# Scoring and placing all four batch elements inside the expert stage, and gathers issued ahead of a copy

## The edit

The front of all four batch elements is taken out of attention's list and put into the expert stage: in the steps -2, -1, 2 and 4, of which the first two are new and stand ahead of the blocks. The rows of an element are sent in the step after its front. The places in on-chip memory and the semaphores that told the fronts in attention from the one in the expert stage go. On GpSimd, in the first layer, the gathers for the next step are issued ahead of the copy of the normalised rows, not behind it.

```diff
-BANKS_OF = {"ST": 2, "P": 1, "V": 1, "FT": 1, "FZ": 1}
-UNIT_KINDS = ("S", "MT", "OT", "FP", "FL", "FR")
-FRONT = [
-    (15, 2, "FT", 0, 0), (15, 4, "FT", 0, 1), (15, 8, "FP", 0, 0), (15, 10, "FT", 1, 0), (15, 12, "FT", 1, 1),
...
-    *((16, 69, "FD", b, t) for b in (1, 2) for t in range(8)),
-]
-PLACED_IN_ATTENTION = B - 1
+BANKS_OF = {"ST": 2, "P": 1, "V": 1}
+UNIT_KINDS = ("S", "MT", "OT")
...
+            FRONT_STEP = [-2, -1, 2, 4]
             A, BB, C = QUADS_OF, QUADS_OF + 1, QUADS_OF + 2
...
-            STEPS = range(QUAD + (C if linear else A))
+            STEPS = range(FRONT_STEP[0], QUAD + (C if linear else A))
...
-                return PLACED_IN_ATTENTION if n == 0 else None
+                return FRONT_STEP.index(n) if n in FRONT_STEP else None
 
             def front_at(n):
-                return [] if group_at(n) is None else range(QUADS_OF)
-
-            FIRST_LATE = PLACED_IN_ATTENTION * QUADS_OF
+                g = group_at(n)
+                return [] if g is None else range(g * QUADS_OF, (g + 1) * QUADS_OF)
...
                         nc.gpsimd.memset(vx[:, :, :, HD:VW], 1.0).then_inc(s["ones"], 1)
                         pool.wait_ge(s["ones"], 1)
+                        pool.wait_ge(s_fill, 16 * FILLS)
...
-                        for q in front_at(n):
-                            done(pool, "turned_zf", q)
-                            shift_rows(pool, FIRST_LATE + q)
+                        for m in front_at(n):
+                            done(pool, "turned_zf", m)
+                            shift_rows(pool, m)
                         if linear:
+                            for m in quads_at(n + 1, A):
+                                gather(m)
                             for m in quads_at(n, C):
                                 done(pool, "norm5", m)
                                 nc.gpsimd.tensor_copy(four(xn, m), zx[:, :, :]).then_inc(s["xn_kept"], 1)
-                            for m in quads_at(n + 1, A):
-                                gather(m)
```

More of the change, by code:

```diff
@@ L108 @@
 PROJECTIONS = [("P", qk, c) for qk in range(2) for c in range(2)]
-BANKS_OF = {"ST": 2, "P": 1, "V": 1, "FT": 1, "FZ": 1}
-UNIT_KINDS = ("S", "MT", "OT", "FP", "FL", "FR")
-FRONT = [
[5 rows of a table removed]
-    *((15, 43 + 3 * t, "FD", 0, t) for t in range(8)),
[3 rows of a table removed]
-    *((16, 69, "FD", b, t) for b in (1, 2) for t in range(8)),
-]
-PLACED_IN_ATTENTION = B - 1
+BANKS_OF = {"ST": 2, "P": 1, "V": 1}
+UNIT_KINDS = ("S", "MT", "OT")
 def schedule():
@@ L141, in schedule @@
             order.append((n + 3, "L", 0, 0))
-        for place_, (d, kind, x, y) in enumerate(STEP):
-            order += [(b, front_kind, i, 0) for step_, at, front_kind, b, i in FRONT if (step_, at) == (n, place_)]
+        for d, kind, x, y in STEP:
             if kind[0] == "P" and kind != "PV":
@@ L173 @@
 VALUES_BANK = {(it.n, it.x): it.eu for it in SCHEDULE if it.kind == "V"}
-FRONT_UNIT = {(it.n, it.kind): it.du for it in SCHEDULE if it.kind in ("FP", "FL", "FR")}
-FRONT_BANK = {(it.n, it.kind, it.x): it.eu for it in SCHEDULE if it.kind in ("FT", "FZ")}
 BEGUN = {n: 2 + max(it.eu for it in SCHEDULE if it.kind == "ST" and it.n == n) for n in range(GROUPS)}
@@ L375, in program @@
         part = sb("part", [P, 2, NT])
-        KINDS = 6 + PLACED_IN_ATTENTION
-        mvs, ves, sds = sb("mvs", [P, KINDS, 2, 4, 2]), sb("ves", [P, KINDS, 2, 4]), sb("sds", [P, KINDS, 2, 4])
+        mvs, ves, sds = sb("mvs", [P, 6, 2, 4, 2]), sb("ves", [P, 6, 2, 4]), sb("sds", [P, 6, 2, 4])
         each_block = dict.fromkeys(("x_turned", "xt_made", "gelu", "down", "y_made"), TOTAL)
@@ L383, in program @@
         late_quad = dict.fromkeys(("turned_f", "otf_ready", "f_product", "f_summed", "turned_zf", "htf_ready", "scored",
-                                   "centred"), QUADS_OF)
+                                   "centred"), QUAD)
         each_group = dict.fromkeys(("chosen", "ranked", "placed", "ex_ready"), GROUPS_OF)
-        each_group.update(ranked=1, unranked=1)
+        each_group.update(unranked=GROUPS_OF)
         each_place = {"up": TOTAL * UP_BANKS}
@@ L408, in each, with moments @@
             return column.rearrange("p (t a) -> p t a", a=1).to_broadcast([P, column.shape[-1], E])
-        def moments(dve, source, m, i, kept=None):
-            j = i if kept is None else kept
+        def moments(dve, source, m, i):
             for t in range(4):
@@ L415, in moments, with deviations, norm @@
             for t in range(4):
-                nc.vector.bn_aggr(mvs[:, j, m % 2, t, :], st6[:, t, :])
+                nc.vector.bn_aggr(mvs[:, i, m % 2, t, :], st6[:, t, :])
             dve.drain()
-            nc.vector.tensor_scalar(ves[:, j, m % 2, :], mvs[:, j, m % 2, :, 1], EPS, None, ALU.add).then_inc(s["var" + str(i)], 1)
-        def deviations(act, m, i, kept=None):
-            j = i if kept is None else kept
+            nc.vector.tensor_scalar(ves[:, i, m % 2, :], mvs[:, i, m % 2, :, 1], EPS, None, ALU.add).then_inc(s["var" + str(i)], 1)
+        def deviations(act, m, i):
             done(act, "var" + str(i), m)
-            nc.scalar.activation(sds[:, j, m % 2, :], ves[:, j, m % 2, :], ACT.Sqrt).then_inc(s["dev" + str(i)], 1)
-        def norm(dve, out_tile, in_tile, m, i, kept=None):
-            j = i if kept is None else kept
+            nc.scalar.activation(sds[:, i, m % 2, :], ves[:, i, m % 2, :], ACT.Sqrt).then_inc(s["dev" + str(i)], 1)
+        def norm(dve, out_tile, in_tile, m, i):
             done(dve, "dev" + str(i), m)
-            nc.vector.reciprocal(ves[:, j, m % 2, :], sds[:, j, m % 2, :])
+            nc.vector.reciprocal(ves[:, i, m % 2, :], sds[:, i, m % 2, :])
             dve.drain()
             for t in range(4):
-                last = nc.vector.tensor_scalar(out_tile(t), in_tile(t), mvs[:, j, m % 2, t, 0:1], ves[:, j, m % 2, t:t + 1],
+                last = nc.vector.tensor_scalar(out_tile(t), in_tile(t), mvs[:, i, m % 2, t, 0:1], ves[:, i, m % 2, t:t + 1],
                                                ALU.subtract, ALU.mult)
             last.then_inc(s["norm" + str(i)], 1)
-        def row_kind(m):
-            g = m // QUADS_OF
-            return 6 + g if g < PLACED_IN_ATTENTION else 4
         def row_moments(dve, m):
-            moments(dve, lambda t: xn[:, 4 * m + t, :], m, 4, row_kind(m))
+            moments(dve, lambda t: xn[:, 4 * m + t, :], m, 4)
         def normalise_rows(dve, m):
-            norm(dve, lambda t: o[:, 4 * m + t, :], lambda t: xn[:, 4 * m + t, :], m, 4, row_kind(m))
+            norm(dve, lambda t: o[:, 4 * m + t, :], lambda t: xn[:, 4 * m + t, :], m, 4)
         def shift_rows(pool, m):
@@ L670, in _ @@
                             last.then_inc(unit_full, 1)
[L671 to L698, removed]
                         elif it.kind == "OT":
@@ L765, in _ @@
                             nc.scalar.activation(ot[:, it.x, :], bank(SUM_BANK), ACT.Copy).then_inc(sum_out, 1)
[L766 to L783, removed]
                         elif it.kind == "OT":
@@ L807, in _ @@
                         n = it.n
[L808 to L812, removed]
                         if it.du is None or it.kind == "OT":
@@ L840, in _ @@
                                     partial[:, :, 0, :], partial[:, :, 1, :], ALU.max).then_inc(joined, 1)
-                        elif it.kind == "FP":
-                            for q in range(2):
-                                m = 2 * n + q
-                                last = nc.vector.tensor_tensor(four(xn, m), four(xn, m), quad((at // BANK) + q), ALU.add)
-                            last.then_inc(unit_done[it.du % 2], 1)
-                            dve.drain()
-                            for m in (2 * n, 2 * n + 1):
-                                row_moments(dve, m)
-                        elif it.kind == "FL":
-                            logits = ps[:, at:at + TILES_OF * E].rearrange("p (t e) -> p t e", e=E)
-                            nc.vector.tensor_reduce(peak[:, :], logits, AX.X, ALU.max)
-                            dve.drain()
-                            nc.vector.tensor_tensor(ex[:, :, :], logits, each(peak[:, :]), ALU.subtract).then_inc(unit_done[it.du % 2], 1)
-                        elif it.kind == "FR":
-                            place_rows(dve, n, at, unit_done[it.du % 2])
                         elif it.kind == "MT":
@@ L905, in _ @@
                                                     pattern=[[0, G4], [1, P]], channel_multiplier=-1).then_inc(masked, 1)
-                        elif it.kind == "FH":
-                            pool.wait_ge(bank_full, FRONT_BANK[it.n, "FZ", it.x] + 1)
-                            shift_rows(pool, 2 * it.n + it.x)
-                        elif it.kind == "FD":
-                            if (it.n, it.x) == (0, 0):
-                                pool.wait_ge(s_fill, 16 * FILLS)
-                            send(pool, it.n, it.x)
```

(55 more changed lines are left out.)

## What the kernel has to compute

```python
x = L0_attn_q_x                      # (4, 1024, 128)
x = x + 0.5 * ffn(layernorm(x))      # first layer
x = x + linear_attention_and_mlp(layernorm(x))
x = x + 0.5 * ffn(layernorm(x))      # second layer, same weights

def ffn(x):                          # D = 128, 16 heads of 8, 8 experts, F = 512
    q, k, v = split(x @ w_qkv)
    o = causal_softmax_attention(q, k, v) @ w_o
    h = layernorm(x + o) * g1 + b1
    probs = softmax(h @ wg)          # the two best of 8 experts, weights renormalised
    moe = sum over the two: (gelu(h @ w1[e] + bb1[e]) @ w2[e] + bb2[e]) * weight
    return layernorm(h + moe) * g2 + b2
```

## Baseline

| what | value |
|---|---|
| median of 3 runs | 2335.47 us (2331.86 to 2348.89) |
| the profiled execution, its span | 2333.16 us, 2331.4 us |
| busy share of PE, DVE, ACT, POOL | 69%, 65%, 51%, 30% |
| 660 to 680 us: PE, DVE, ACT, POOL busy | 0, 0, 0, 15.12 us |
| 800 to 900 us: PE, DVE, ACT, POOL busy | 60.74, 71.75, 55.39, 29.58 us |
| 2000 to 2100 us: PE busy, DMA share | 70.36 us, 0.76 |
| granted TensorE clock, 540 to 560 us and 580 to 600 us | 1.00, 0.57 |
| element 3's front in the first layer: first copy of the turned rows, first send | 713.53 us, 751.33 us |
| first layer, VectorE's waits for gathered results (L1359), in order | 4.0, 9.1, 12.0, 9.0, and 24.2 us in two |

### Its profile

One profiled execution on the slowest core, in us unless ns is written; L12 is line 12 of the kernel. 1 busy time (PEld: TensorE's weight loads), 2 busy tenths in 40 slices (PEclk: granted clock), 3 DMA queues, 4 the chain that ended last, 5 costly groups with the idle time before them and its releaser, 6 DMA issues. The chain is left out here.

```text
span 2331.4 us, 36473 instructions
## 1 busy us (share of the span) xinstructions
PE 1613.3 (69%) x11170; PEld 956.9 (41%) x11170; DVE 1507.1 (65%) x4600; ACT 1195.4 (51%) x2883; POOL 705.4 (30%) x930
## 2 busy tenths in 40 slices
PE   3589999998808556657433345999999985287771
PEld 1223333333408555546412222333433342287671
DVE  5658888888503288678777946788888855133332
ACT  2147776877406445635422121777777762254440
POOL 2012222322461423321333210223232226342333
PEclk9569998999558878878766665899999985698895
DMA  2472121210018753525100003030303000498881
GB/s 76 83 166 40 26 40 25 35 22 1 18 38 267 236 155 106 159 71 167 57 10 9 0 10 49 19 45 20 45 20 45 8 1 27 135 306 283 256 282 39
DMA packets 132059, 198.30 MB, mean 85 GB/s; under 512 B 21106, under 2 KB 95900, under 8 KB 131868
## 3 DMA queue, kind: packets, MB, share of 16 engines
q1 hardware_dynamic: 91736, 164.35, 26.3%
q0 software_dynamic: 8192, 16.79, 2.3%
q10 hardware_dynamic: 31940, 14.85, 2.2%
HBM read 137.96 MB, written 33.31 MB: 73 GB/s over the span
## 5 line engine op out<-in xcount | busy, mean ns | idle before, releaser
L761 ACT ACTIVATE f_pt<-ps 128x512 f32<-128x512 f32 (+3 forms) x1536 | 659.6, 502 | 317.0 <-PE ps L714 309.9
L828 DVE CUSTOM_DVE_ANT_0 f_junk<-ps,sb_mask 128x256 bf16<-128x256 f32 (+3 forms) x1024 | 450.9, 485 | 131.9 <-PE ps L657 128.5
L714 PE MATMUL ps<-f_qt,f_ka 32*128 32x512 f32 (+3 forms) x1536 | 454.0, 461 | 33.4 <-ACT f_pt L761 30.4
L657 PE MATMUL ps<-f_ka,f_qs 32*128 32x512 f32 (+3 forms) x1536 | 353.8, 468 | 71.6 <-DMA f_ka<-f_raw 40.1
L728 PE MATMUL ps<-f_pt,f_va 128*9 128x512 f32 (+3 forms) x3072 | 350.5, 531 | 15.5 <-POOL f_pt L904 15.5
L834 DVE TENSOR_REDUCE f_partial<-ps 128x2 f32<-128x1024 f32 x256 | 309.4, 1219 | 30.5 <-PE ps L657 28.7
L714 PEld LDWEIGHTS ps<-f_qt,f_ka 32*128 32x128 f32 x1536 | 209.5, 193 | 227.3 <-ACT f_pt L761 180.5
L1264 ACT ACTIVATE f_experts_h<-ps,f_experts_wb 128x128 f32<-128x128 f32 x736 | 209.3, 374 | 146.4 <-PE ps L1155 134.9
L657 PEld LDWEIGHTS ps<-f_ka,f_qs 32*128 32x128 f32 x1536 | 152.7, 197 | 310.5 <-DVE f_partial L834 81.2
L1165 PE MATMUL ps<-f_experts_wb,f_experts_h 128*128 128x128 f32 x1472 | 221.5, 299 | 61.0 <-DVE f_experts_yb L1399 43.7
L902 POOL TENSOR_TENSOR sb_gate<-sb_cst 128x1 f32<-128x1 f32 x256 | 49.4, 193 | 680.3 <-ACT f_pt L761 680.1
(11 more groups left out here) (176 smaller groups left out, 2138.0 us busy)
## 6 DMA issues: line engine op xcount, KB each, us to landing
f_experts_wb<-weights SPq DMA_DIRECT2D x184, 578.0 KB, 5.4
f_experts_xb<-rows_in SPq DMA_DIRECT2D x184, 64.0 KB
rows_out<-f_experts_yb ACTq DMA_DIRECT2D x184, 64.0 KB
f_qs<-f_hi SPq DMA_DIRECT2D x256, 32.0 KB
f_ka<-f_hi SPq DMA_DIRECT2D x256, 32.0 KB
rows_in<-sb_mask SPq DMA_DIRECT2D x4, 1472.0 KB
f_xt<-sb_ft SPq DMA_DIRECT2D x8, 512.0 KB, 2.9
f_qs<-f_raw SPq DMA_DIRECT2D x128, 32.0 KB
```

What stands on the lines that cost most here:

```text
L657: last = nc.tensor.matmul(ps[:, c0:c0 + kk1 - kk0], qs[strip(h), g, i * P:(i + 1) * P], ka[strip(h), g, kk0:kk1], start=True, stop=True)
L714: nc.tensor.matmul(bank(bank_at(it, a), width), ka[strip(h), g, j * P:(j + 1) * P], qt[strip(h), n % 2, c0:c0 + width], start=True, stop=T ...
L761: nc.scalar.activation(pt[:, slot(n, it.x), head_of(it, a), 0:width], bank(bank_at(it, a), width), ACT.Exp, scale=SCALE).then_inc(bank_don ...
L828: last = nc.vector.tensor_tensor_reduce(junk[:, it.du % 2, a, 0:width], ps[:, at + a * BANK:at + a * BANK + width], mask[:, BANK - width:B ...
```

## Measured

Change in run time: -3.0%.

The changed kernel takes 2266.74 us (median of 4 runs, 2248.91 to 2274.72) where the kernel before took 2342.18 us beside it: ratio 0.9701, 95% interval 0.9648 to 0.9754, so 3% faster. The profiled execution has a span of 2265.4 us (2331.4 before).

What follows compares the result with a forecast made beforehand. The prediction saw one core waiting on chains, not on an engine. Its terms summed as 2335 - 94 - 45 + 28 + 45 = 2269 us; it predicted 2268 us, range 2215 to 2312.

Steps and rivals of the forecast that it cites:

- Blocks start earlier: Ahead of the expert blocks in both layers: blocks start near 655 us instead of 702, 47 us less per layer, 94 in all.
- The last step of attention with its tail: End of the first attention: without scoring, last step and tail take 34 us instead of 88, so attention ends near 597 us.
- A usual step: First attention: a usual step takes about 33 us, against 88 us for the last one with scoring in its queues.
- The other part, from there to the blocks: Attention's end to first block: about 4 us joining, 27 scoring batch 0, 20 for 16 sends, 7 landing and loading.
- Gathers: First experts: gathers ahead of the copy no longer wait for the normalised rows; 45 us of VectorE's 58 us waits saved.
- Scoring in steps 2 and 4, first experts: First experts: scoring batches 2 and 3 costs about 19 us of VectorE each, less 10 us from step 0: +28 us.
- The second experts: Second experts: one scoring left a 20 us hole before a weight load; a second, and sends ending late, cost +45 us.
- The forecast way to slower: Group starts: every late send holds back rows and weights, 45 us in four places, 180 us, giving 2376 us; slower 0.05.

## Looking back

### Why the prediction was right in its sum, and what its steps measured

**Main cause.** In the kernel before, GpSimd sent the rows of two batch elements inside the attention stage, after every other engine had finished, and the stage could not end before: 32 indirect DMAs at 1.26 us each, from 654.18 to 693.37 us in the first layer, 39 us in each of two layers. With only these sends moved beside the blocks of experts, and all scoring left in attention, the kernel took 2273.23 us against 2338.26 us, a ratio of 0.9718 (0.9682 to 0.9754); the whole change took 2266.74 us. The second part is the order of the gathers: with them put back behind the copy the changed kernel took 2299.54 us, 32.8 us more. Taking the scoring itself out of attention earned nothing: with the gathers behind the copy in both, sends alone gave 2273.23 us, and sends with all scoring moved 2299.54 us, 26 us worse. Taken one after another, the sends took 65 us off, the scoring put 26 back, and the gathers took 33 off: 72 us from 2338.26 to 2266.74.

**Blocks start earlier: forecast 94 us, measured 92.** They start 41.3 us earlier in the first layer; in the second they start 90.1 us earlier, of which 39.1 had been gained ahead of that attention (its first reciprocals stand at 1541.76 us, not 1580.89), so 51 us are its own. The sum held, its parts did not. The last step of attention with its tail was put at 34 us and took 44.0 in the first layer. TensorE's granted clock was 1.00 up to 565 us, 0.63 in 565 to 580 and 0.53 in 580 to 612, near the lower of its two levels, 1.2 GHz; TensorE had been busy 23.50 of 25 us before it fell and was still busy 28.46 of 32 us after. These are the busy times by stretch of the changed kernel (length, then busy time of PE, PEld, DVE, ACT and POOL, granted clock, DMA share, GB/s):

```profile
540.00:565.00 25.00, 23.50 (x190) 9.31 (x190) 22.93 (x71) 19.80 (x47) 6.65 (x16) 1.00 0.00 1
565.00:580.00 15.00, 13.55 (x80) 5.00 (x72) 3.38 (x11) 8.88 (x25) 4.16 (x10) 0.63 0.01 1
580.00:612.00 32.00, 28.46 (x130) 9.59 (x126) 0.95 (x1) 15.90 (x37) 3.80 (x9) 0.53 0.00 1
```

The clock fell in the last step of the kernel before as well (0.67 over its 88.07 us), so taking the scoring out did not bring this about. How long the step lasts goes with the clock. These are the same step with the same 192 matmuls, in both layers of the changed kernel, of that kernel with its gathers put back behind the copy, and of that kernel with all four elements scored ahead of the blocks, two lines each in this order:

```profile
566.45:610.49 44.04, 40.56 (x192) 13.87 (x192) 2.38 (x7) 23.60 (x57) 7.48 (x18) 0.53 0.00 1
1840.86:1877.16 36.30, 32.99 (x192) 11.57 (x192) 2.38 (x8) 23.02 (x57) 7.49 (x18) 0.76 0.00 1
575.37:611.66 36.29, 32.98 (x192) 11.54 (x192) 2.37 (x7) 23.01 (x57) 7.48 (x18) 0.76 0.00 1
1881.80:1915.78 33.98, 30.66 (x192) 10.96 (x192) 2.38 (x8) 22.88 (x57) 7.49 (x18) 0.85 0.00 1
573.86:612.31 38.45, 34.61 (x192) 12.24 (x192) 2.37 (x8) 23.36 (x57) 7.49 (x18) 0.69 0.00 1
1826.73:1868.57 41.84, 38.04 (x192) 12.81 (x192) 2.37 (x7) 23.58 (x57) 7.49 (x18) 0.59 0.00 1
```

TensorE is idle for 3.3 to 3.8 us in each; all the rest of the difference, 34.0 to 44.0 us, is its busy time at a granted clock of 0.85 down to 0.53. So 34 us is the best of the six, and the forecast took it for the usual; why the clock falls sooner in one execution than in another is not shown. (A usual step was put at 33 us; the two ahead of the last took 27.2 us each in the kernel before, at a granted clock of 1.00.)

The other part, from there to the blocks, was put at 58 us and took 51.0: 27.2 us to the first send, 20.2 of sends, and 3.6 from there to the first block, where 7 were forecast.

**Why the change paid there: credit half misplaced.** The forecast counted two losses in front of the blocks, the scoring in the last step and the sends behind it, and 58 us to pay back. But the two are not worth the same. In the first layer, scoring out of attention shortens it by 40.5 us (reciprocals at 610.49, not 651.03), and one element must then be scored and sent ahead of the first block, which takes 51.0 us where a bare start takes 9.5 (650.11 to 659.63 with the sends alone moved): 41.5 us back. In the second layer attention is 52.7 us shorter (335.4 us from its first reciprocals to its last, not 388.1) and 44.2 us go back (53.3 and 9.1). That exchange is close to even. What is left are the sends: without them at the end of attention the blocks follow it by 9.5 us, and not by 51.8.

**Gathers: forecast 45 us, measured 33.** The forecast was that gathers issued ahead of the copy no longer wait for the normalised rows. That mechanism held: six waits of VectorE for gathered results went from 58.2 to 18.0 us, in three (6.3, 6.8 and 4.9 us). The term was over-sized by 12 us in the changed kernel; in the kernel before, with one element scored beside the blocks and not two, the same edit alone took 48.5 us off.

**Scoring in steps 2 and 4, first experts: forecast +28 us, measured +31.** The changed kernel scores two elements beside the blocks of this stage, in steps 2 and 4, and the kernel before one. With the gathers behind the copy in both, the time from the first block to the last combining went from 554.7 us (702.8 to 1257.4) to 585.5 us (662.7 to 1248.2). With the gathers ahead of the copy in both it went from 507.5 to 552.7 us, which is 45 us more. So how the stage's time is shared between this term and the gathers depends on which is counted first. Both together are free of that: the forecast was 17 us less, and the stage went from 554.7 to 552.7 us, 2 us less.

**The second experts: forecast +45 us, measured +24, from a row that was misread.** From the first block to the end it is 335.0 us, and was 310.9. The forecast took the gap in the chain of the kernel before, from 2055.83 us to the weights' landing at 2075.57, for a hole of 20 us left by one scoring, and counted on a larger loss from two. A gap in the chain is not an idle engine. TensorE was busy 15.06 of those 19.78 us, at a DMA share of 0.95:

```profile
2055.83:2075.61 19.78, 15.06 (x129) 14.32 (x127) 8.16 (x37) 9.07 (x32) 11.54 (x12) 1.00 0.95 318
```

With no element scored beside them these blocks took 303 us, so the one scoring cost some 8 us. And in the kernel before, the trace shows no wait of TensorE for rows once the blocks have begun. In the changed kernel the other thing that was forecast came, sends that end after their blocks are due: the third element's rows kept TensorE waiting 10.9 us and the fourth's 9.7 us. These are its waits behind the first block, 1932 to 2265 us:

```profile
PE ps L1045 <- DMA f_experts_xb<-rows_in: 21.2, 3, 10.9
```

That is near the 24 us, but other waits moved too, so not all of it is assigned. The term was over-sized by 21 us.

Summed, these terms are -92, -33, +31 and +24, or -70 us; with 4 us more between the first experts and the second attention that is the 66 us by which the profiled executions differ. The medians differ by 75, and the interval allows 58 to 82. The over-sized terms, 12 us too much gain and 21 us too much loss, stand against each other, so the total (2268 forecast, 2266.74 measured) is closer than its parts, and to that extent it is luck: four executions of the changed kernel alone lie between 2248.91 and 2274.72 us. The forecast way to slower, 45 us at each of four late starts, did not come: two elements beside the blocks cost 58 us in the first layer's stage and 32 in the second's, 90 in all and not 180, measured against a kernel with all four scored ahead of the blocks (2271.85 us).

### What to carry to other kernels

Look first at the stretches in which one engine is busy and all others show zero: here 39 us at the end of a stage, held by one queue of sends that nothing needed yet. Moving only that queue past the end of the stage gave 65 us, where the whole change gave 72. Moving the gathers ahead of the copy, alone, gave 48.5 us. The two together, with the scoring left where it was, were not run; if they add up, which is an estimate from these two runs, that kernel would take some 2225 us and beat the change.

Work moved from a crowded step beside another busy stage is not hidden by that: here it cost 90 us beside the blocks and 87 ahead of them. Time it by where its results are due: TensorE waited for the third element's rows from 2053.5 us, and the last send landed at 2062.6. Whether scoring and sending a step earlier would have spared that wait was not run.

Before taking a gap in a chain for lost time, look at what the engines did in it.

### What the runs showed of the hardware that had not been expected

The same small VectorE instructions took several times as long beside an elementwise one on GpSimd. These are from placing the first element and then the second in the changed kernel (DVE timeline; the first pair with GpSimd idle, the second beside its shifting of rows):

```profile
636.02 0.15 DVE L484 TENSOR_SCALAR sb_table<-sb_expert 1x23 int32<-1x23 f32 x1
...
636.25 0.22 DVE L486 TENSOR_TENSOR sb_slot<-sb_slot,sb_chosen 128x64 f32<-128x64 f32 x1
...
657.60 1.60 DVE L484 TENSOR_SCALAR sb_table<-sb_expert 1x23 int32<-1x23 f32 x1
...
659.27 1.31 DVE L486 TENSOR_TENSOR sb_slot<-sb_slot,sb_chosen 128x64 f32<-128x64 f32 x1
```

POOL's rows of that time:

```profile
657.88 1.27 POOL L419 TENSOR_TENSOR sb_o<-sb_o,sb_rows 128x512 f32<-128x512 f32 x1
659.24 1.26 POOL L421 TENSOR_TENSOR sb_o<-sb_o,sb_rows 128x512 f32<-128x512 f32 x1
```

The VectorE instruction that had taken 0.15 us alone, L484, ended at 659.20, as GpSimd's L419 of 1.27 us did (659.15), and L486 ended with L421 (660.58 and 660.50). In the second layer the same two took 1.67 and 1.31 us beside the same instructions of GpSimd. The Trainium skill's page "SBUF — State Buffer" (section "Who interferes with whom") states that a VectorE instruction with two SBUF inputs contends with a GpSimd instruction that reads SBUF; the 1.31 us of the two-input L486 beside L421, against 0.22 us alone, agrees. L484 has one input, and no run here tells why it was held as well. It is small here: from the start of L484 to the start of L499 it was 1.7 us alone and 5.6 us beside GpSimd's work, some 4 us at one placement.

All 256 scatters and gathers of the program stand in GpSimd's queue, with 0.96 us of GpSimd for each send and 1.26 us from one to the next, which is why 32 of them are a cost of their own. The Trainium skill's page "DMA: Bandwidth & Descriptors" (section "Issuing engine by pattern") gives indirect DMAs to GpSimd; no run here issued one from another engine.
